# In a step of attention, the fifth score group of the next-but-one unit is computed ahead of the outputs of unit v - 1

### What is the reference?

```python
x = x + 0.5 * ffn(layernorm(x), Wg, w1, w2)
# attention
q, k, v = heads(layernorm(x) @ w_qkv.T)          # 16 heads, head_dim 16
scores = where(causal, q @ k.T / 4, min)          # 512 x 512 for each head
x = x + (softmax(scores) @ v) @ w_o.T
x = x + 0.5 * ffn(layernorm(x), Wg, w1, w2)
```

### What was edited?

Two terms of one sum change places: S[4] (the fifth score group) now stands in front of `outputs`.

```diff
-        return (normal + S[0] + N[0] + S[1] + N[1] + turns + N[2] + S[2] + N[3] + S[3] + work + outputs + S[4] + N[4] + S[5] +
+        return (normal + S[0] + N[0] + S[1] + N[1] + turns + N[2] + S[2] + N[3] + S[3] + work + S[4] + outputs + N[4] + S[5] +
                 N[5] + project)
```

### What does the profiler show before the change?

One profiled execution on the slowest core, in us unless ns is written; L12 is line 12 of the kernel. 1 busy time (PEld: TensorE's weight loads), 2 busy tenths in 40 slices (PEclk: granted clock), 3 DMA queues, 4 the chain that ended last, 5 costly groups with the idle time before them and its releaser, 6 DMA issues. The chain is left out here.

```text
span 872.3 us, 15775 instructions
## 1 busy us (share of the span) xinstructions
PE 765.8 (88%) x6076; PEld 670.4 (77%) x6076; DVE 452.7 (52%) x848; ACT 369.6 (42%) x611; POOL 310.6 (36%) x363
## 2 busy tenths in 40 slices
PE   5789999999999558888788787776899999999995
PEld 3479999999999546555556554454699999999995
DVE  7755544544453056757655667256554445444630
ACT  4215534554453001546553646523154445444531
POOL 3164364446422452132221212201644644464223
PEclk9899999999999877889988999978999999999998
DMA  9334454245401223220121120052344542554112
GB/s 333 105 119 119 108 148 124 64 118 144 126 9 18 25 96 146 75 76 20 58 77 58 45 75 27 26 164 57 91 119 133 142 125 48 142 137 124 18 18 24
DMA packets 60070, 80.27 MB, mean 92 GB/s; under 512 B 11140, under 2 KB 46980, under 8 KB 59988
## 3 DMA queue, kind: packets, MB, share of 16 engines
q1 hardware_dynamic: 44660, 60.35, 20.6%
q0 software_dynamic: 15360, 19.23, 11.9%
HBM read 51.72 MB, written 19.01 MB: 81 GB/s over the span
## 5 line engine op out<-in xcount | busy, mean ns | idle before, releaser
L610 DVE SCALAR_TENSOR_TENSOR first_h_lo<-first_ps_h,first_h_hi 128x320 fp32r<-128x320 f32 x128 | 62.9, 492 | 104.5 <-ACT first_h_hi L469 104.5
L610 DVE SCALAR_TENSOR_TENSOR second_h_lo<-second_ps_h,second_h_hi 128x320 fp32r<-128x320 f32 x128 | 62.9, 491 | 104.6 <-ACT second_h_hi L469 104.6
L386 POOL DMA_INDIRECT after_first<-first_scaled,first_add_now x40 | 69.4, 1734 | 115.6 <-ACT first_scaled L462 113.0
L386 POOL DMA_INDIRECT out_dram<-second_scaled,second_add_now x40 | 69.2, 1729 | 116.1 <-ACT second_scaled L462 113.5
L1100 DVE TENSOR_REDUCE at_maxima<-at_ps_front 128x4 f32<-128x512 f32 (+2 forms) x96 | 96.3, 1038 | 15.9 <-PE at_ps_front L1228 15.4
L984 POOL TENSOR_SCALAR_AFFINE_SELECT at_probs<-at_probs 128x512 f32<-128x512 f32 x64 | 39.9, 635 | 170.8 <-ACT at_probs L1040 169.9
L1040 ACT ACTIVATE at_probs<-at_ps_keys 128x768 f32<-128x768 f32 (+1 forms) x96 | 81.6, 876 | 25.1 <-PE at_ps_keys L1259 23.5
L721 PE MATMUL first_ps_o<-first_w_hi,first_h_hi 128*128 128x256 f32 x320 | 91.2, 285 | 0.0
L721 PE MATMUL second_ps_o<-second_w_hi,second_h_hi 128*128 128x256 f32 x320 | 91.2, 285 | 0.0
L721 PE MATMUL first_ps_o<-first_w_lo,first_h_hi 128*128 128x256 f32 x320 | 90.0, 281 | 0.0
L721 PE MATMUL first_ps_o<-first_w_hi,first_h_lo 128*128 128x256 f32 x320 | 90.0, 281 | 0.0
(11 more groups left out here) (271 smaller groups left out, 1765.0 us busy)
## 6 DMA issues: line engine op xcount, KB each, us to landing
first_w_raw<-in_L_ffn_w_dram SPq DMA_DIRECT2D x16, 1024.0 KB, 8.6
second_w_raw<-in_L_ffn_w_dram SPq DMA_DIRECT2D x16, 1024.0 KB, 7.1
at_q_stack<-at_pre_hi SPq DMA_DIRECT2D x16, 256.0 KB, 2.4
at_k_stack<-at_pre_hi SPq DMA_DIRECT2D x16, 256.0 KB, 2.5
x<-_attn_hidden_states_dram SPq DMA_DIRECT2D x4, 512.0 KB, 5.6
normed_rows<-first_xn SPq DMA_DIRECT2D x4, 512.0 KB, 6.7
x<-after_first SPq DMA_DIRECT2D x4, 512.0 KB, 5.5
at_q_stack<-at_pre_lo SPq DMA_DIRECT2D x8, 256.0 KB, 2.6
```

Source lines behind the costliest of these rows:

```text
L386: pool.indirect_dma_start(sum_rows, bass.IndirectOffsetOnAxis(ap=add_now[par][:, s:s + 1], axis=0), scaled[par][:, s, :], None, bounds_che ...
L610: v.scalar_tensor_tensor(h_lo[:, f, a * HALF:(a + 1) * HALF], ps_h[:, f % 2, a, 0:HALF], 0.0, h_hi[:, f, a * HALF:(a + 1) * HALF].bitcast( ...
```

### How long did it take before?

| | |
|---|---|
| median of 3 runs | 874.63 us (874.03 to 878.36) |
| span of the profiled execution, first to last instruction | 872.3 us |
| time of the profiled execution | listed as its span alone; the median stands 2.3 us above that span |
| TensorE busy | 765.8 us, 88% of the span |
| VectorE, ScalarE, GpSimd busy | 452.7, 369.6, 310.6 us |
| granted TensorE clock, mean | 0.948 of full |

### What was expected?

No engine fills a step, so the order sets the pace, VectorE and TensorE waiting in turn. Terms 4.8 + 0.5 + 0.2 - 0.4 + 0.3 = 5.4 us take 874.6 to 869.2 us; range 866.0 to 873.5.

### Did it help?

Run time went down by 1.1%.

The changed kernel takes **865.47 us** (median of 4 runs, 864.14 to 867.15) where the kernel before takes 874.98 (median of 4). The ratio is 0.9889 with a 95% interval of 0.9863 to 0.9915: 1.1% faster, 9.5 us, where 5.4 were forecast. The predicted range ended at 866.0.

What follows compares the result with a forecast made beforehand.

Steps and rivals of the forecast that it cites:

- The mechanism of the order: In attention steps, S4's reduction (1.18 us) moves into VectorE's idle 1.44 us during the output matmuls.
- S4's slot: On TensorE, S4 ahead of the outputs delays their end by 0.43 us, at most 0.52.
- The failed step: In steps with work, everything from S5's reduction to the turns hangs on it through VectorE, so 0.6 us passes on.
- Step 7, project: In step 7, where project follows N5 and is bound by TensorE, only 0.2 us is saved.
- Steps 11 to 13: In the three steps without work, S4 waits for S2's reduction: -0.4, 0.3 and 0 us saved.
- the pauses ahead of S4: On TensorE, S4 waiting for S2's reduction holds back the outputs: 0.57 us in step 11, 0.3 in step 12.
- The 7.1 us: Whole saving if S4 finds its slot free in steps 11 to 13, each then giving 0.6 us.
- The clock rival: TensorE's clock: one low stretch (2 us) more gives 871.2 us, chance 0.10; one fewer 867.2, chance 0.08.
- pace elsewhere: Division, an exponential or a maxima transfer holds S0, S1 or the turns, so nothing is saved: 874.6 us, chance 0.14.
- the slower one: S4 stalls ahead of the outputs in every step, with work too: 879.8 us, chance 0.08.
- step 1: First step, with no division ahead of S4: 0.5 us saved, 1.18 less S5's distance of 0.69 behind S4.
- steps 2 to 6 and 8 to 10: Eight steps with a work item, each 0.6 us shorter because S5's reduction ends earlier: 4.8 us.

Runs made afterwards that it cites:

- experiment 8: Changed kernel with S4's matmuls between the transposes and the output matmuls, on TensorE alone: 862.49 us, ratio to before 0.9853.
- experiment 1: Kernel before, with one added wait: GpSimd clears key tiles 1 to 3 only after VectorE's negation. 870.62 us against 874.1, ratio 0.9944.
- experiment 2: Changed kernel with an added wait that holds GpSimd's clears of key tiles 1 to 3 until VectorE's negation: 865.37 us, ratio to before 0.9894.
- experiment 3: Changed kernel with one extra GpSimd select over scrap ahead of the clear of key tile 1: 870.04 us, ratio to before 0.9949.
- experiment 5: Changed kernel with the old order in the three steps without a work item (11 to 13): 867.19 us, ratio to before 0.9903.
- experiment 6: Kernel with the new order only in steps 11 to 13 and the old one in all steps with a work item: 874.02 us, ratio to before 1.000.
- experiment 4: Changed kernel with the new order on TensorE alone, VectorE keeping the old list: 884.34 us, ratio to before 1.0104.
- experiment 7: Changed kernel with the old order in steps 11 to 13 and GpSimd's clears of tiles 1 to 3 behind the negation: 865.23 us, ratio to before 0.9888.

### Why was the prediction wrong?

**The mechanism of the order was right, but its term was too large.** VectorE's reduction went under the output matmuls, N5 waits for the division, the outputs end later and the saving passes to the turns. The division-to-maximum part shrank by 1.04 (2.98 to 1.94), where I had 1.09 (0.66 + 0.43). The term that was mis-sized is S4's slot. In step 7, from the start of the work item to the division, before took 458.87 - 455.01 = 3.86 and after 454.78 - 450.21 = 4.57: 0.71 more, not 0.43, nor the upper bound of 0.52. Behind the outputs S4's tail had overlapped N4, and I carried this overlap to a place where the neighbour is a full-array transpose. By experiment 8 that is 0.12 for the overlap (0.55 less 0.43) and 0.16 for the neighbours. Measured gain of the order: 0.33 in a plain step, forecast 0.6.

**The failed step is the sentence that everything after S5's reduction "hangs on this reduction through VectorE (negation, S0, S1), so the saving passes on".** It carried the negation over with whatever time it had before, 0.58 us, without reading its row, and so put what could be saved there at nothing. Its neighbour L1110, of the same 128 x 16 elements, took 0.18 in the same timeline. 0.40 of the 0.58 was GpSimd. The change freed it as a by-product: the negation now comes 1.04 us sooner behind the division, while the clears of tiles 2 and 3, which wait for N5's exponential, keep their distance from it to 0.11. Experiments 1 to 3 show this by taking it away, finding nothing left to take, and putting it back. In size: 0.39 to 0.41 in eight intervals of experiment 1, as much again taken for 5 to 6, where the clock differs too, and 0.26 for 13 to 14 (8.74 in experiment 3, 8.48 after), 3.9 us in all. The forecast was 4.1 short (9.5 for 5.4). That the two numbers are so near is luck: the order was forecast 2.8 too high (the table below), and the clock and what was not separated gave about as much.

**Step 7, project:** 0.2 was forecast, and by the rows it is 0. Project starts 1.24 behind the division after (509.62 - 508.38 in step 11) and 1.94 before (518.03 - 516.09): 0.70 saved, 0.71 spent ahead of it.

**Steps 11 to 13:** the pauses ahead of S4 were near the forecast: 0.55 and 0.30 in steps 11 and 12 (0.57 and 0.3 forecast), 0.55 in step 13. From S3 to the division the three steps spend 1.18, 0.92 and 1.17 us, and behind it they give back 0.70, 1.44 and 1.37 (the expectation of experiment 5; project cuts the first short). That is 0.24 saved, but 0.39 and 0.26 of what steps 12 and 13 give back is the negation. The order alone comes to -0.48, 0.13 and -0.06, in sum -0.4 where -0.1 was forecast. The large saving from 13 to 14 (1.35) is step 13 giving back with no S4 ahead of the next outputs, not a gain of the three steps together. The 7.1 us that the prediction gives for steps without the pause leave out its own 0.2 of step 7; its terms make 7.3.

**The clock rival came in, both ways.** In the interval 7 to 8 the clock was 0.83 before and full after (us, busy times, then PEclk):

```profile
458.87:478.90 20.03, 17.47 (x138) 12.47 (x138) 11.95 (x18) 7.92 (x12) 2.49 (x4) 0.83 0.13 46
```

```profile
454.78:472.96 18.18, 15.01 (x138) 10.51 (x140) 11.53 (x18) 7.81 (x12) 2.49 (x4) 1.00 0.17 65
```

That is 1.85 us for an interval in which the order gives nothing, near the 2 us of my estimate. Against it stands the interval 14 to 15, where a low stretch is new in after (+1.46):

```profile
545.00:548.00 3.00, 2.54 (x14) 1.18 (x16) 0.00 (x0) 2.05 (x3) 0.74 (x2) 0.65 0.00 0
```

The first isn't chance alone: in the profiled runs of before and experiment 1 (old order) this interval took 20.0, in those of experiment 6 (old order in step 7) and 4 (old order on VectorE) 19.7 and 19.6, and in the six with S4 moved on both engines in step 7 (after and experiments 2, 3, 5, 7 and 8) 18.0 to 18.2. In size it is not the pace: experiment 3 has the slower step of experiment 1 (10.81 and 10.80) and yet took 18.2. Why the shift by some tenths of a us does it, no run here tells. The rival "pace elsewhere" was wrong, and so was the slower one: there is no stall in step 7.

**The sum, term by term.** The first division hides one more piece. TensorE's turns of step 2 (L1239) came 0.61 earlier in after (379.43 for 380.04), and 0.27 of that was there at the turns before them (365.17 for 365.44), where the order had not yet changed anything: step 1 gave 0.34. The division of step 2 then came 0.20 later, since its own S4 stands ahead of it. What the order alone gave:

| term | forecast | in the traces |
|---|---|---|
| steps 2 to 6 and 8 to 10 | 8 x 0.6 = 4.8 | 8 x 0.33 = 2.64 |
| step 1 | 0.5 | 0.34 |
| step 7 | 0.2 | 0 |
| steps 11, 12, 13 | -0.4, 0.3, 0 | -0.48, 0.13, -0.06 |
| sum | 5.4 | 2.6 |

To this come 3.9 for the negation and 1.0 net for the clock (0.63 from 5 to 6, being 1.36 less 0.73; 1.85; less 1.46). With the 0.27 ahead of the change and the 0.7 lost behind the last division that is the 6.9 us of the profiled pair within 0.2.

**What stays open.** The medians differ by 9.5, not 6.9. Run to run the same kernel moves by several us with the clock: of experiment 1's twelve runs the two with a mean clock of 0.954 and more took 866.2 and 866.7, and the three at 0.944 took 871.2 to 872.1. How much of the last 2.6 us is fewer low stretches in the other runs was not separated. So the sum came nearer to the measured time than its terms deserve: the order was forecast 2.8 too high, and 3.9 of negation were missing.

### What carries over to other kernels?

When a VectorE instruction takes three times what its twin takes, look at what GpSimd does in that moment before you treat the duration as fixed. An instruction's end right behind another engine's end is the sign. And when work is moved to another neighbour, price it at its own span at least: an overlap belongs to the old place. Where a moved item would wait for a dependence of its own, put work that is ready ahead of it, as the transposes stand ahead of S4 in experiment 8.

### What did the runs show of the hardware?

- A VectorE `TENSOR_SCALAR` of 128 x 16 took 0.17 us alone and up to 0.58 beside a GpSimd select, and ended 0.03 us behind it (before, and experiments 1 and 3). The wait stands inside the duration of the instruction, not as idle time ahead of it. GpSimd's list was not on the path; its timing was.
- The second negation (L1110, two inputs) shows the same where it meets a clear: in step 1 it took 0.49 us before and 0.56 after, again ending 0.03 behind the clear, and 0.18 in experiments 1 and 2, where the clear waits for it.
- The clock of TensorE is lowered or not after pauses that look alike (PE busy 1.80 and 1.81 of 3 us, clock 0.80 and 1.00), and single low stretches that cost 1.5 to 1.9 us (intervals 7 to 8 and 14 to 15) decide between versions that differ by less.
